# Scores of two head pairs issued together, key tile by key tile, in the first and last pass of a causal attention and expert kernel

## The chip, the cores and the metric

One Trainium2 chip, all eight of its cores. Two cores share one batch of four: both work on the whole sequence of 512 tokens for what every token needs, and each finishes the 256 tokens that are its own. The time is device microseconds of the slowest core; the kernel before takes 225.76 us, the median of three runs (225.69 to 225.84).

## The reference

A block of three stages on `x` of 4 x 512 x 128, float32:

```
x = x + 0.5 * ffn(layernorm(x))     # first block
x = x + attn(layernorm(x))          # cosine similarity, softmax, times x, plus x
x = x + 0.5 * ffn(layernorm(x))     # second block

ffn(x): x = x + mla_attention(rmsnorm(x))   # 16 heads of 8, latent keys and values of 64, RoPE, causal
        x = x + moe(rmsnorm(x))             # 4 experts of 512 hidden units, one chosen by argmax
```

The change lies in `mla_attention`: scores q·k over a causal mask, softmax over the keys, times v.

## The kernel before, in words

**Three passes.** A pass is one `ffn` over 256 queries. Passes 0 and 1 are the two halves of the queries of the first block, pass 2 is the second block for the core's own 256 tokens (every second token, so that both cores have the same causal work). `ITEM_OF` says to which block a pass belongs, `FIRST_TILE` its first query tile.

**Heads.** Sixteen heads are held as four groups of four heads; a group has two pairs. In `qs` and `ks` each head of a group has its own 32 rows (`rows_of`), so a score matmul contracts 32 rows and uses a quarter of TensorE's rows; the four heads of a group use four different quarters.

**Maxima, then scores.** For each group `max_unit` (L1128) first computes q·k with queries on the partitions, VectorE (`maxima`, L1374) masks it and takes each row's maximum, `split_max` cuts the maximum into two parts, TensorE turns them (`T_MAX`), and VectorE adds them into `qs` (`shift_queries`, L1401). Then `score_unit` (L1145) computes k·q with keys on the partitions, already shifted by the maximum, ScalarE takes the exponential into `pT` (`exponential`, L749), GpSimd clears what lies after the diagonal (`future_keys` in passes 0 and 1, `later_keys` in pass 2), and TensorE multiplies `pT` by the values (`SUM`, L989). A score unit is one pair of heads and some key tiles: `PAIR_UNITS` gives pass 0 one unit per pair (key tiles 0 and 1), pass 1 two, pass 2 two (key tiles 3, 1 and 0, then key tile 2). So pass 0 has 8 score units, pass 2 has 16; "score 0" to "score 15" below are these, and "maximum 0" to "maximum 15" the units of `max_unit`.

**Banks.** Score and maximum units share three double banks of the accumulator memory, `score0` to `score2`, each one half per head of a pair. `score_banks` deals them out in rotation, in the order of the schedule. A unit waits in `take_pair` until the reader of the unit before it in the same double bank is done: VectorE for a maximum, ScalarE's exponential for a score. Other stages use the small banks `work`.

**The order.** Every engine walks one list, `SCHEDULE`, which `schedule` makes from the string `MERGE`: each letter takes the next event of one stream (`m` maxima, `t` the splitting and turning of them, `s` scores, `p` the products with the values, `e` the experts, and so on). It is an order written out by hand; nothing reorders it at run time, and each engine does its part of the events in that order. `OWN` is 34 matmuls (L865, L866) that work out the experts' outputs for tokens that did not choose them; in the list it stands after maximum 7 of pass 0 and before the first maximum of pass 1.

**Filler.** `WARM` names events before which TensorE runs matmuls whose result nobody reads (`keep_warm`, L1116). `T_MAX2` of pass 0 has 21 of them.

Of the kernel before, what the change touches and what calls it, by code (L numbers as in the profile page):

```python
# [18 lines left out]
F32R = mybir.dt.float32r  # L19
# [5 lines left out]
P = 128  # L25
# [14 lines left out]
GROUP = NPAIR // NG  # L40
# [4 lines left out]
OWN = QUERIES[1]  # L45
# [58 lines left out]
PER_GROUP = tuple(len(units) for units in GROUP_UNITS)  # L104
N_SCORE = tuple(NG * n for n in PER_GROUP)

# [3 lines left out]
def first_query(item, kt):  # L110

    return max(0, kt - FIRST_TILE[item]) * DIAGONAL[item]
# [33 lines left out]
def events_of(stream, item):  # L146
# [8 lines left out]
    elif stream == "s":  # L155
        values = [] if item and ITEM_OF[item] == ITEM_OF[item - 1] else [("work", "V", ITEM_OF[item])]
        names = values + [("score", unit) for unit in range(N_SCORE[item])]
# [26 lines left out]
ff1fffq650qfq8f7qsgggumggmtgg3tmmsgmsmtmm2mpmmmmmmmmmmmtmmm4tstssttstmttpssttppsstspssttpsscpspcsscp  # L184
spscscspsspcppoccpeecoeeeeeeeepeeeeeceeecceeeeceeceeceeeececcceeoeoeeeeceeeeeeeeceeeeeeeceeeeeeeeeee
eefrfrfrffffffffffffqfqfqfqfgsfgggummggmmtmggmmumtmmmmsmmmsststpstmsstptssstssppspssspppppcccccoccce
ecoeeeeeeeeeceeeeeeceeeeeeeeeeeeeeee
# [3 lines left out]
def schedule():  # L191
# [6 lines left out]
    return out  # L198
# [24 lines left out]
def work_banks():  # L223
# [25 lines left out]
    ('work', 'CENTER', 0): 2, ('work', 'LATENT', 0): 2, ('work', 'T_Z', 0): 8, ('work', 'LATENT_W', 0): 4,  # L249
    ('work', 'V', 0): 4, ('work', 'PUT_Q0', 0): 9, ('max', 3, 1): 3, ('max', 6, 1): 5,  # L250
    ('work', 'T_MAX2', 0): 21, ('work', 'HIDDEN0', 1): 4, ('work', 'RROW', 1): 15, ('work', 'DOTS0', 1): 4,
    ('work', 'LATENT', 1): 3, ('work', 'T_OWN', 1): 9, ('work', 'Q', 1): 5, ('work', 'K', 1): 4,
    ('work', 'PUT_K0', 1): 9, ('max', 0, 2): 1, ('work', 'T_OUT1', 2): 3, ('work', 'T_O', 2): 3,
    ('work', 'WO', 2): 1, ('work', 'T_X2', 2): 2, ('work', 'LOGIT', 2): 2, ('work', 'T_OH', 2): 4,
    ('work', 'HIDDEN0', 2): 1, ('max', 8, 1): 5, ('max', 10, 1): 4, ('work', 'SUM21', 2): 3,
    ('max', 14, 2): 1, ('score', 3, 1): 1}
# [9 lines left out]
def program(nc, x_in, out, w):  # L266
    ctx = ExitStack()
    with ctx:
# [241 lines left out]
        def scores(item, what, unit):  # L510

            return SCORE_AT[what, unit, item]
# [344 lines left out]
        def _(pe):  # L857
# [822 lines left out]
```

## Time and profile before

| what | value |
|---|---|
| median of three runs | 225.76 us |
| the profiled execution's own time | 227.11 us |
| its span on the slowest core, core 0 | 225.3 us |
| spans of the eight cores | 222.3 to 225.3 us |
| mean granted TensorE clock, core 0 (eight cores) | 0.83 (0.83 to 0.86) |
| TensorE matmul busy | 194.9 us, 87% |
| VectorE busy | 119.1 us, 53% |
| ScalarE busy | 92.4 us, 41% |
| GpSimd busy | 48.9 us, 22% |
| score matmuls (L1159) | 160, 18.7 us busy |
| maximum matmuls (L1142) | 96, 17.8 us busy |

Times inside a trace count from the span's start on core 0. Pass 0 has its scores between 32 and 76 us, pass 1 between 77 and 90 us, pass 2 between 173 and 193 us. The granted clock is given as a share of full speed: 1.00 is 2.4 GHz and 0.50 is 1.2 GHz.

### The profile page before, as it was taken

How to read it: one execution, taken by the hardware profiler on the slowest of the kernel's cores; microseconds unless marked ns; L12 is line 12 of the kernel's file. 1: busy time of each engine (PE TensorE's matmuls, PEld its weight loads, DVE VectorE, ACT ScalarE, POOL GpSimd, SP SyncE). 2: the span in 40 equal slices, each digit the busy share in tenths (PEclk: the TensorE clock that was granted, in tenths of full speed). 3: DMA queues.
4: the chain of work that ended last, by engine and by line, in shares of the span. 5: the costliest groups of instructions: out<-in, count | busy, mean ns of one | idle time of the engine just before them, and what ended most of it. 6: DMA issues, size and time to landing. Idle time of an engine off the chain costs nothing.

```text
span 225.3 us, 3755 instructions; the slowest of 8 cores (222.3 to 225.3 us)
## 1 busy us (share of the span) xinstructions
PE 194.9 (87%) x1343; PEld 129.4 (57%) x1353; DVE 119.1 (53%) x455; ACT 92.4 (41%) x166; POOL 48.9 (22%) x123
## 2 busy tenths in 40 slices
PE   3995789959598899999999979798896789998995
PEld 1643346623245556599899636564473456545994
DVE  5259489397996433413531315669598831126100
ACT  3040876000014899555455264123711435422451
POOL 6760004040013255200200110140000437510000
PEclk9999985785769999699999999888866555588888
DMA  2696000000000000000000000000000000000000
GB/s 60 123 251 209 0 3 0 0 0 4 0 0 0 3 0 1 3 3 0 0 3 1 3 0 0 0 0 0 3 0 1 0 3 0 4 0 0 0 3 23
DMA packets 3738, 3.97 MB, mean 18 GB/s; under 512 B 1540, under 2 KB 3208, under 8 KB 3464
## 3 DMA queue, kind: packets, MB, share of 16 engines
q1 hardware_dynamic: 3720, 3.74, 6.4%
q8 instruction: 11, 0.18, 0.3%
q14 instruction: 7, 0.06, 0.1%
HBM read 3.60 MB, written 0.13 MB: 17 GB/s over the span
## 4 chain that ended last, share of the span: by engine, by line
PE 66%; DVE 20%; ACT 6%; issue 4%; POOL 2%; DMA 1%; DVEq 0%; ACTq 0%
PE score L1176 11%; PE work L989 8%; PE work L1119 8%; DVE score L1384 7%; PE score L1159 5%; PE score L1142 3%; PE work L865 3%; PE work L895 3%; PE score L1119 2%; PE work L904 2%; PE work L886 2%; PE work L923 2%; PE work L872 2%; PE work L897 2%; PE work L896 2%
## 5 line engine op out<-in xcount | busy, mean ns | idle before, releaser
L762 ACT ACTIVATE pT<-score 128x768 f32<-128x768 f32 (+2 forms) x40 | 30.7, 849 | 46.0 <-PE score L1159 46.0
L1119 PE MATMUL work<-mask_q,ident_b 128*128 128x512 bf16 x96 | 30.3, 452 | 3.9 <-DVE rope_b_k L1360 2.1
L1176 PE MATMUL score<-w,hid 128*128 128x128 f32 x192 | 31.6, 290 | 0.1
L1384 DVE CUSTOM_DVE_ANT_0 score<-score,mask_q 128x128 f32<-128x128 f32 (+3 forms) x64 | 29.2, 522 | 4.6 <-PE score L1142 4.5
L1176 PEld LDWEIGHTS score<-w,hid 128*128 128x128 f32 x192 | 26.7, 201 | 0.8 <-ACT hid L853 0.5
L853 ACT ACTIVATE hid<-work,b 128x256 f32<-128x256 f32 x38 | 18.0, 475 | 17.3 <-PE work L897 17.3
L632 POOL TENSOR_SCALAR_AFFINE_SELECT pT<-pT 128x256 f32<-128x256 f32 x32 | 12.1, 407 | 53.4 <-ACT pT L762 53.4
L1142 PE MATMUL score<-ks,qs 32*128 32x256 f32 (+3 forms) x96 | 17.8, 507 | 5.6 <-DVE row_max L1384 4.9
L989 PE MATMUL work<-pT,v 128*32 128x256 f32 (+3 forms) x320 | 21.2, 410 | 0.6 <-DVE qs L1406 0.3
L1159 PE MATMUL score<-qs,ks 32*128 32x256 f32 (+3 forms) x160 | 18.7, 375 | 3.4 <-DVE row_max L1384 1.8
L1119 PEld LDWEIGHTS work<-mask_q,ident_b 128*128 128x128 bf16 x101 | 11.1, 117 | 15.5 <-issue 7.9
L1384 DVE CUSTOM_DVE_ANT_0 score<-score,own_mask 128x512 f32<-128x512 f32 (+1 forms) x32 | 16.8, 589 | 5.8 <-PE score L1142 5.7
L652 POOL TENSOR_TENSOR pT<-pT,own_keep 128x128 int32<-128x128 int32 (+1 forms) x24 | 12.4, 549 | 33.2 <-ACT pT L762 33.2
L1159 PEld LDWEIGHTS score<-qs,ks 32*128 32x128 f32 x160 | 13.1, 242 | 10.0 <-issue 4.8
L1142 PEld LDWEIGHTS score<-ks,qs 32*128 32x128 f32 x96 | 8.5, 229 | 14.5 <-DVE row_max L1384 8.6
L989 PEld LDWEIGHTS work<-pT,v 128*32 128x32 f32 x320 | 10.4, 134 | 8.5 <-issue 3.9
L895 PE MATMUL work<-xe,w 128*128 128x256 f32 x38 | 14.4, 379 | 1.0 <-DVE xe_low L1486 0.9
L1384 DVE DVE_READ_ACCUMULATOR2_ANT row_max<- 128x1 f32 x96 | 13.3, 138 | 0.0
L1119 PE MATMUL score<-mask_q,ident_b 128*128 128x512 bf16 x33 | 10.8, 466 | 1.9 <-DVE row_max L1384 1.8
L1486 DVE SCALAR_TENSOR_TENSOR xe<-chosen,n2T_high 128x256 fp32r<-128x256 bf16 x12 | 5.1, 423 | 11.9 <-PE work L897 7.6
L897 PE MATMUL work<-xe,w 128*128 128x256 f32 x38 | 11.0, 291 | 0.0
L896 PE MATMUL work<-xe_low,w 128*128 128x256 f32 x38 | 11.0, 290 | 0.0
(244 smaller groups left out, 301.4 us busy)
## 6 DMA issues: line engine op xcount, KB each, us to landing
hid<-in_W1T SPq DMA_DIRECT2D x1, 1024.0 KB
w<-in_W2T SPq DMA_DIRECT2D x1, 1024.0 KB, 10.6
x_rows<-in_x SPq DMA_DIRECT2D x1, 256.0 KB, 3.0
cos<-in_cos SPq DMA_DIRECT2D x1, 256.0 KB, 4.3
sin<-in_sin SPq DMA_DIRECT2D x1, 256.0 KB, 4.4
own_cos<-in_own_cos SPq DMA_DIRECT2D x1, 128.0 KB, 9.9
own_sin<-in_own_sin SPq DMA_DIRECT2D x1, 128.0 KB, 9.8
pick_own<-in_pick_own SPq DMA_DIRECT2D x1, 128.0 KB, 8.9
```

The source lines that it names most:

```text
L652: ins = pool.tensor_tensor(bits, bits, own_keep[:, 0:n, :].rearrange("p n q -> p (n q)").unsqueeze(1).to_broadcast([P, 2, n * STEP]), ALU. ...
L762: nc.scalar.activation(dst, src, ACT.Exp, scale=SCALE).then_inc(sc_free[i].sem, 1)
L853: nc.scalar.activation(hid[:, c % 4, 0:OWN], W[i][:, 0:OWN], ACT.Relu, bias=b1[:, c:c + 1])\
L895: pe.matmul(bank[:, 0:cols], high, x_high, start=True, stop=False)
L896: pe.matmul(bank[:, 0:cols], high, x_low, start=False, stop=False)
L897: return pe.matmul(bank[:, 0:cols], low, x_high, start=False, stop=True)
L989: last = pe.matmul(bank[32 * j:32 * j + 32, q0:q0 + seen], v[:, col:col + 32], pT[:, g % 2, j, at:at + seen], start=(kt == 0 and g % 2 == ...
L1119: pe.matmul(bank[:, :], ident_b[:, :], mask_q[:, :], start=True, stop=True)
L1142: last = pe.matmul(SC[i][:, j, to:to + cols], q_rows[:, (first + qt) * P:(first + qt + 1) * P], k_rows[:, 0:cols], start=True, stop=True)
L1159: last = pe.matmul(SC[i][:, j, at:at + seen], k_rows[:, k0:k0 + P], q_rows[:, base + q0:base + OWN], start=True, stop=True)
L1176: last = pe.matmul(accum_y[:, t * P:(t + 1) * P], hid[:, c % 4, t * P:(t + 1) * P], w2[:, c, :], start=False, stop=(c == NCH - 1 and t == ...
L1384: ins = V_.tensor_tensor_reduce(SC[i][:, j, to:to + cols], SC[i][:, j, to:to + cols], masks[:, T - cols:T], 1.0, LOWEST, ALU.add, ALU.max, ...
```

## The change

`TOGETHER` marks passes 0 and 2. In them one event of the stream of scores, `scores`, stands for both pairs of a group; in the string `MERGE` the letter of the second of each two is gone, and the list made from it holds both events one after the other at the place of the first. TensorE handles both in one call, `score_units`: it takes both double banks first, and then issues the matmuls key tile by key tile, both pairs within a key tile, instead of one pair after the other. The number, size and filler of the matmuls are the same, and so are the values of `WARM` (its entries only stand in another order). Pass 1 is as before. The other engines still do one unit at a time, but at the new places in the list, and the rotation of the double banks follows the new order.

```
+TOGETHER = (True, False, True)
-        names = values + [("score", unit) for unit in range(N_SCORE[item])]
+        names = values + [("scores", unit) for unit in range(0, N_SCORE[item], GROUP if TOGETHER[item] else 1)]
 (in schedule)
-    return out
+    return [each for what, k, item in out
+            for each in ([("score", k + i, item) for i in range(GROUP if TOGETHER[item] else 1)] if what == "scores" else [(what, k, item)])]

-            def score_unit(item, unit):
+            def score_units(item, unit):
                 g, u = divmod(unit, PER_GROUP[item])
-                i, k = scores(item, "score", unit)
-                base = FIRST_TILE[item] * P
-                take_pair(i, k)
-                keep_warm(("score", unit, item), SC[i][:, 0, :])
+                base, units = FIRST_TILE[item] * P, range(u, u + (GROUP if TOGETHER[item] else 1))
+                banks = [scores(item, "score", unit + n) for n in range(len(units))]
+                for n, (i, k) in enumerate(banks):
+                    take_pair(i, k)
+                    keep_warm(("score", unit + n, item), SC[i][:, 0, :])
                 if u == 0:
                     pe.wait_ge(*read_out(item, f"T_MAX{g}"))
-                for pair, kt, at in GROUP_UNITS[item][u]:
-                    ...
-                last.then_inc(sc_full[i].sem, 1)
+                for tiles in zip(*(GROUP_UNITS[item][v] for v in units)):
+                    for (i, _), (pair, kt, at) in zip(banks, tiles):
+                        ...
+                        if kt == GROUP_UNITS[item][u][-1][1]:
+                            last.then_inc(sc_full[i].sem, 1)
```

Order of events around the change, before and after (`Sn` is the double bank dealt to the event):

```
pass 0  before: max 2 S2, max 3 S0, score 0 S1, PUT_K3, max 4 S2, score 1 S0, max 5 S1, max 6 S2, max 7 S0, OWN
        after:  max 2 S2, max 3 S0, score 0 S1, score 1 S2, PUT_K3, max 4 S0, max 5 S1, max 6 S2, max 7 S0, OWN
        before: max 12 S1, max 13 S2, max 14 S0 (of pass 1), score 2 S1, T_MAX2, score 3 S2, score 4 S0, T_MAX3, score 5 S1
        after:  max 12 S1, max 13 S2, max 14 S0 (of pass 1), score 2 S1, score 3 S2, T_MAX2, score 4 S0, score 5 S1, T_MAX3
pass 2  before: score 0 S0, max 12 S1, max 13 S2, max 14 S0, score 1 S1, score 2 S2, score 3 S0, T_MAX1, SUM00,
                score 4 S1, max 15 S2, score 5 S0, score 6 S1, T_MAX2, SUM01, score 7 S2, ...
                score 12 S1, T_OUT0, score 13 S2, score 14 S0, score 15 S1, SUM20
        after:  score 0 S0, score 1 S1, max 12 S2, max 13 S0, max 14 S1, score 2 S2, score 3 S0, T_MAX1, SUM00,
                score 4 S1, score 5 S2, max 15 S0, score 6 S1, score 7 S2, T_MAX2, SUM01, ...
                score 12 S1, score 13 S2, T_OUT0, score 14 S0, score 15 S1, SUM20
```

## Rows read from the trace of the kernel before

**Rows 1.** Page: TensorE's busy time, and the chain that ended last by engine.

```profile
PE 194.9 (87%) x1343; PEld 129.4 (57%) x1353; DVE 119.1 (53%) x455; ACT 92.4 (41%) x166; POOL 48.9 (22%) x123
...
PE 66%; DVE 20%; ACT 6%; issue 4%; POOL 2%; DMA 1%; DVEq 0%; ACTq 0%
```

**Rows 2.** Chain in order of time, first scores: start us, us, engine line.

```profile
32.56 0.69 PE score L1159 x4
33.25 1.15 PE work L923 x2
...
36.59 0.98 PE score L1142 x5
37.57 5.98 PE work L865 x32
```

**Rows 3.** Timeline of VectorE there: start, length, engine, line, operation.

```profile
33.73 0.14 DVE L1384 DVE_READ_ACCUMULATOR2_ANT row_max<- 128x1 f32 x1
...
36.40 0.14 DVE L1384 DVE_READ_ACCUMULATOR2_ANT row_max<- 128x1 f32 x1
```

**Rows 4.** Timeline of TensorE there.

```profile
34.33 0.79 PE L1142 MATMUL score<-ks,qs 32*128 32x128 f32 x4
```

**Rows 5.** Timeline of VectorE, 61 to 70 us.

```profile
61.69 0.14 DVE L1384 DVE_READ_ACCUMULATOR2_ANT row_max<- 128x1 f32 x1
...
62.72 0.14 DVE L1384 DVE_READ_ACCUMULATOR2_ANT row_max<- 128x1 f32 x1
...
68.06 0.17 DVE L1399 TENSOR_TENSOR max_parts<-row_max,max_parts 128x8 f32<-128x8 f32 x1
```

**Rows 6.** Timeline of TensorE, 60 to 70 us.

```profile
61.88 0.69 PE L1159 MATMUL score<-qs,ks 32*128 32x256 f32 x4 [0.53 <-DVE row_max L1384]
...
64.19 4.88 PE L1119 MATMUL work<-mask_q,ident_b 128*128 128x512 bf16 x17 [0.22 <-issue]
68.90 0.38 PE L913 MATMUL work<-ident,max_parts 128*128 128x128 f32 x2
```

**Rows 7.** Stretches: busy us of each engine, then TensorE's granted clock.

```profile
37.50:42.40 4.90, 4.90 (x26) 3.74 (x25) 3.05 (x20) 1.11 (x1) 0.91 (x6) 0.50 0.00 0
42.40:43.60 1.20, 1.20 (x11) 0.95 (x10) 0.00 (x0) 0.00 (x0) 0.00 (x0) 1.00 0.00 0
62.50:66.30 3.80, 3.58 (x10) 1.34 (x10) 3.77 (x10) 0.81 (x1) 0.77 (x2) 0.50 0.00 0
66.30:69.00 2.70, 2.70 (x14) 1.32 (x13) 1.90 (x3) 0.00 (x0) 0.00 (x0) 1.00 0.00 0
172.20:196.00 23.80, 20.78 (x186) 12.72 (x191) 10.35 (x40) 10.78 (x17) 12.14 (x24) 0.50 0.00 1
```

**Rows 8.** Timeline of TensorE, 70 to 74 us: one unit alone, two in a row.

```profile
70.63 0.44 PE L1159 MATMUL score<-qs,ks 32*128 32x256 f32 x4
...
73.01 0.46 PE L1159 MATMUL score<-qs,ks 32*128 32x256 f32 x8
```

**Rows 9.** Timeline of VectorE in the last pass.

```profile
174.02 0.14 DVE L1384 DVE_READ_ACCUMULATOR2_ANT row_max<- 128x1 f32 x1
...
175.05 0.70 DVE L1384 CUSTOM_DVE_ANT_0 score<-score,own_mask 128x512 f32<-128x512 f32 x1
```

**Rows 10.** Timeline of TensorE in the last pass.

```profile
173.44 1.01 PE L1159 MATMUL score<-qs,ks 32*128 32x64 f32 x6 [0.72 <-DVE row_max L1384]
...
183.99 0.48 PE L1159 MATMUL score<-qs,ks 32*128 32x128 f32 x2 [0.95 <-ACT pT L762]
...
188.28 2.36 PE L989 MATMUL work<-pT,v 128*32 128x256 f32 x32
...
193.16 4.01 PE L989 MATMUL work<-pT,v 128*32 128x256 f32 x64
```

**Rows 11.** Timeline of ScalarE in the last pass.

```profile
182.91 2.21 ACT L762 ACTIVATE pT<-score 128x1024 f32<-128x1024 f32 x3 [3.45 <-PE score L1159]
...
191.68 1.02 ACT L762 ACTIVATE pT<-score 128x1024 f32<-128x1024 f32 x1 [0.53 <-PE score L1159]
```

More of the change, by code:

```diff
@@ L248 @@
 WARM = {
[L249 to L256, printed above, removed]
+    ('work', 'CENTER', 0): 2, ('work', 'LATENT', 0): 2, ('work', 'LATENT_W', 0): 4, ('work', 'PUT_Q0', 0): 9,
+    ('work', 'T_MAX2', 0): 21, ('work', 'T_Z', 0): 8, ('work', 'V', 0): 4, ('max', 10, 1): 4,
+    ('max', 3, 1): 3, ('max', 6, 1): 5, ('max', 8, 1): 5, ('score', 3, 1): 1, ('work', 'DOTS0', 1): 4,
+    ('work', 'HIDDEN0', 1): 4, ('work', 'K', 1): 4, ('work', 'LATENT', 1): 3, ('work', 'PUT_K0', 1): 9,
+    ('work', 'Q', 1): 5, ('work', 'RROW', 1): 15, ('work', 'T_OWN', 1): 9, ('max', 0, 2): 1,
+    ('max', 14, 2): 1, ('work', 'HIDDEN0', 2): 1, ('work', 'LOGIT', 2): 2, ('work', 'SUM21', 2): 3,
+    ('work', 'T_O', 2): 3, ('work', 'T_OH', 2): 4, ('work', 'T_OUT1', 2): 3, ('work', 'T_X2', 2): 2,
+    ('work', 'WO', 2): 1}
 WORK_AT = work_banks()
@@ L1143, in max_unit @@
                 last.then_inc(sc_full[i].sem, 1)
-            def score_unit(item, unit):
+            def score_units(item, unit):
                 g, u = divmod(unit, PER_GROUP[item])
-                i, k = scores(item, "score", unit)
-                base = FIRST_TILE[item] * P
-                take_pair(i, k)
-                keep_warm(("score", unit, item), SC[i][:, 0, :])
+                base, units = FIRST_TILE[item] * P, range(u, u + (GROUP if TOGETHER[item] else 1))
[3 more added lines that the diff above has]
+                    keep_warm(("score", unit + n, item), SC[i][:, 0, :])
                 if u == 0:
                     pe.wait_ge(*read_out(item, f"T_MAX{g}"))
-                for pair, kt, at in GROUP_UNITS[item][u]:
-                    k0, q0, p = kt * P, first_query(item, kt), 2 * g + pair
-                    seen = OWN - q0
-                    for j in range(2):
-                        q_rows, k_rows = [stack[rows_of(p, j), p // GROUP, :].bitcast(F32R) for stack in (qs[ITEM_OF[item]], ks)]
-                        last = pe.matmul(SC[i][:, j, at:at + seen], k_rows[:, k0:k0 + P], q_rows[:, base + q0:base + OWN], start=True, stop=True)
-                last.then_inc(sc_full[i].sem, 1)
+                for tiles in zip(*(GROUP_UNITS[item][v] for v in units)):
+                    for (i, _), (pair, kt, at) in zip(banks, tiles):
+                        k0, q0, p = kt * P, first_query(item, kt), 2 * g + pair
+                        seen = OWN - q0
+                        for j in range(2):
+                            q_rows, k_rows = [stack[rows_of(p, j), p // GROUP, :].bitcast(F32R) for stack in (qs[ITEM_OF[item]], ks)]
+                            last = pe.matmul(SC[i][:, j, at:at + seen], k_rows[:, k0:k0 + P], q_rows[:, base + q0:base + OWN], start=True, stop=True)
+                        if kt == GROUP_UNITS[item][u][-1][1]:
+                            last.then_inc(sc_full[i].sem, 1)
             def own_values(item):
@@ L1192, in _ @@
                 elif what == "score":
-                    score_unit(item, k)
+                    if not TOGETHER[item] or k % GROUP == 0:
+                        score_units(item, k)
                 elif what == "max":
```

8 lines of the change are left out of this document (4 added, 4 removed).

## The prediction, made before the changed kernel ran

> **What bounds the kernel now.** I read the page first. TensorE is busy 87% of the span and owns 66% of the chain that ended last, VectorE 20%, ScalarE 6% [rows 1]. That alone would speak for any edit that packs matmuls closer, so the next question is what stands on the chain where the change works. I followed the chain in order of time through the three places where scores are issued, and then the timelines of TensorE, VectorE and ScalarE there, for the event that ended each wait.
>
> In pass 0 the chain runs through scores twice. The first time it is score 0 (32.56), the matmuls of `PUT_K3`, maxima 6 and 7, and `OWN` from 37.57 on [rows 2]. The second time it is score 2 at 61.88, which waited for VectorE, and behind it the 21 filler matmuls (17 of them in one row of 4.88 us) up to `T_MAX2` at 68.90 [rows 6]. VectorE had the input of `T_MAX2` ready at 68.06 + 0.17 = 68.23 [rows 5], so the filler and not VectorE sets this point. In the last pass TensorE waits for VectorE ahead of score 0 (0.72 us) and for ScalarE ahead of score 6 (0.95 us) [rows 10]. At each of these places a score unit is late because a double bank is not yet read out. The stream of columns itself is not what it waits for.
>
> **The change part by part.** It adds and removes no instruction, so each part is a matter of when.
>
> *The packing itself.* It buys little. Where two score units already stand side by side and both banks are free, eight matmuls take 0.46 us, against 0.44 us for four [rows 8]: the four heads overlap already in the old order. What the new order saves is the second unit's time where the two stood apart: 0.44 to 0.69 us in pass 0 [rows 6, 8], up to 1.01 us for the three key tiles of the last pass [rows 10]. It counts only where that second unit was on the chain; I count this inside the sums below.
>
> *First place, scores 0 and 1.* `take_pair` now wants both banks before the first matmul. Bank S2 belongs to maximum 2, which VectorE ends at 33.73 + 0.14 = 33.87 [rows 3]. So score 0 starts at about 33.92 where it started at 32.56 [rows 2]. Queued behind it are `PUT_K3`, maxima 4 to 7 and `OWN`. In the old order maximum 4 (34.33 [rows 4]) followed score 0 by 1.77 us, with `PUT_K3` between them; now it comes at 35.69, 1.36 later. Its VectorE part ended at 36.40 + 0.14 = 36.54 [rows 3] and now ends at 37.90. Maximum 7 is dealt S0 after maximum 4, so it cannot start before 37.95. Maxima 6 and 7 together took 0.98 from 36.59 to `OWN` at 37.57 [rows 2], one unit alone takes 0.79 [rows 4]; so `OWN` starts near 38.74 instead of 37.57: +1.17 us. Score 1, no longer in the way behind maximum 4, is already in this sum. `OWN` hides nothing, because VectorE's next maximum needs TensorE after it. What it can do is give half back: its first 4.90 us had the clock at 0.50 with 26 matmuls, the next 1.20 us at 1.00 with 11 [rows 7], 0.19 against 0.11 us for one. If the clock rises at the same time as before, 1.17 us fewer of slow work cost 1.17 x 0.11 / 0.19, about 0.65. Bounds 0.6 and 1.2; below that only if VectorE's maxima of pass 1 had been waiting, which they do not after `OWN`.
>
> *Second place, scores 2 and 3.* Score 2 waited for maximum 12 (VectorE ends it at 61.69 + 0.14 = 61.83) and now also waits for maximum 13, ended at 62.72 + 0.14 = 62.86 [rows 5]: +1.03 us, exactly on the chain. Score 3 moves from behind `T_MAX2` to ahead of the filler, overlapping score 2, and frees nothing on the chain, since VectorE adds the turned maxima into `qs` meanwhile. The filler is the same 21. At 0.50 one takes about 0.4 us (ten matmuls in 3.80), at 1.00 half of it (14 in 2.70) [rows 7]. If the clock rises at 66.30 as before, `T_MAX2` is late by half of what the filler is; if it rises later by as much as the work, by all of it. With the first place that is (0.65 + 1.03) / 2 = 0.8, or 1.17 + 1.03 = 2.2. I take the middle, 1.5, because the eight cores' clocks rise at different points of the work and the slowest core counts. Beyond `T_MAX2` the rest of pass 0 goes by VectorE's steps between the turned maxima and keeps its length.
>
> *Last pass.* Score 0 now waits for the bank of maximum 10, ended at 174.02 + 0.14 = 174.16 [rows 9], and starts at 174.2 where it was 173.44: +0.77. Maximum 12 stands behind both scores, and VectorE, which had started it at 175.05 hardly after its last [rows 9], sits idle as long. In exchange score 1 is no longer behind maximum 14, its exponential comes early, and `SUM00` stops waiting for it. I take +0.3 at `SUM00`, between 0 and 0.77. Scores 6 and 7 now go together and want the bank of exponential 5. A large exponential takes 1.02 us [rows 11]; the run of three from 182.91 [rows 11] reaches the end of its second at 184.95. So score 6 goes from 183.99 [rows 10] to 185.0, +1.0, and `T_MAX2` and `SUM01` stand behind it. Later pairs (10 and 11, 12 and 13) each wait for the later of two banks and give back a second unit's time, so this holds at about +0.9 at `SUM10` (188.28 [rows 10]). At the end, exponential 12 (191.68 + 1.02 = 192.70 [rows 11]) is 0.9 later, scores 14 and 15 both wait for it until 193.6, and the sums that started at 193.16 [rows 10] start near 194.0: +0.8. Bounds 0.3 (the first wait alone, the rest given back) and 1.2.
>
> *A rule to weigh.* The exponentials and the masked maxima read 1024 and 512 columns from these banks in 1.02 and 0.70 us [rows 9, 11], longer than the matmuls that fill them when both pairs stand ready (0.46 [rows 8]).
>
> The Trainium skill, TensorEngine Tiling, section "PSUM Bottleneck", says that tiling speeds up TensorE but not the read-out of the accumulators, which can become the bound. The trace agrees at the waits above. The other way, TensorE: Matmul & The Clock Gate, section "Part 3: Packing small matmuls — row/col tiling", gives 3.07x for four 32-row tiles; by it every pair of units would cost little more than one, which is the first rival below.
>
> **The sum.** 1.5 + 0.8 = 2.3 us. The profiled execution took 227.11 us, with a span of 225.3 us and 1.8 us around it; it becomes 229.4. The median of the runs is 1.35 below the profiled one, so 225.76 + 2.3 = 228.1 us.
>
> **The rivals.** *Faster: TensorE is the bound and the packing pays.* For it: 87% busy, and score matmuls on the chain. Against it: rows 8, and the waits. If the second units' time came off the chain (0.69 in the first place, 1.01 twice in the last pass) and the new waits cost nothing, 225.76 - 2.7 = 223.1. It decides if a bank's reader is already done when the first pair is ready, that is, if score 2 starts before 62.8. Chance 0.10.
>
> *Slower: the granted clock rises later.* It rose at 42.40 and at 66.30 in this trace, and only near 196 in the last pass, whose 24 us at 0.50 hold 20.8 us of TensorE work [rows 7]. In each case it had long runs of matmuls just before. The change puts a wait and a later start there. If at 66.30 it stays at 0.50, all 21 filler matmuls cost 0.4: 8.4 against the 6.4 from 62.50 to 68.90 [rows 6, 7], so 2.0 more on top of 2.2, and with the last pass 5.0: 230.8. With the first place's half given back all the same, 1.68 + 2.0 + 0.8 = 4.5: 230.3, which I take as this rival's time. It decides where a rise that stood at 66.30 comes after the last filler matmul. Chance 0.18.
>
> *Nothing measurable.* The first wait is halved by `OWN`, the second by the filler, and the last pass comes out even, as its pairs give back what they wait: 0.8 and a gain of 0.7 there, near 225.9. Chance 0.07.
>
> *The change does not do what it says*: the pairs would still not overlap because only one bank comes free at a time. `take_pair` excludes it; the wait is ahead of both.
>
> **How the numbers follow.** The forecast with its own range (226.3 to 229.6) has 0.65, the late clock 0.18, the gain 0.10, nothing 0.07. A difference under 0.2% (0.45 us) can't be told from none here. Slower: 0.65 and 0.18, of which 0.01 falls within 0.2%, so 0.82; same 0.07 and that 0.01: 0.08; faster 0.10. For 8 in 10 the range goes from 226.0, leaving out the gain and nearly all of "nothing", to 230.4, which takes in one late rise.
>
> **What would show it.** Score 0 of pass 0 starts right after VectorE's read-out of maximum 2, `OWN` 0.6 to 1.2 later than before; score 2 a microsecond later and in one row of eight with score 3; `T_MAX2` 0.8 to 2.2 later; score 0 of the last pass after maximum 10, score 6 after exponential 5, the closing sums about 0.8 later relative to the pass's start. The prediction is wrong if `T_MAX2` keeps its distance from the start of pass 0, if VectorE has no gap ahead of maximum 12, or if the last pass's stretch at 0.50 gets shorter by a clock that rises early.

## The result and the profile after

The changed kernel takes 226.6 us (median of 10 runs, 226.26 to 227.08) where the kernel before took 225.76 beside it (10 runs, 224.87 to 225.99). The ratio is 1.0046, with a 95% interval of 1.0032 to 1.006. So it is slower, by 225.76 x 0.0046 = 1.04 us. The forecast said 228.1, slower by 2.3, and 226.0 to 230.4 for eight in ten. 226.6 lies in that range, near its lower end. Direction and most waits were right and the size was wrong by more than a factor of two. Ratios and means over executions leave out, here and below, executions in which one half of the chip ran at a lower clock than the other, and ratios go by means, so they can differ a little from the quotient of the medians.

Before stages are compared, one thing about the trace that the prediction was made from. The kernel before was run again, unchanged. Three views of span and mean granted TensorE clock by core follow: the first trace of before,

```profile
core 7: 223.8 us, clock 0.844
```

the same kernel run again,

```profile
core 2: 224.2 us, clock 0.869
core 7: 220.7 us, clock 0.892
```

and the changed kernel.

```profile
core 4: 221.4 us, clock 0.900
core 7: 225.0 us, clock 0.879
```

In the first trace every stretch from 138 or 139 us on that stands at 1.00 in all the others stands at 0.81, on all eight cores. That belongs to the execution: no other trace of this study has it. All stage lengths of "before" from here on are therefore from the second run of it. Core 2 is its slowest core, core 7 the slowest of after.

The page of the kernel before, run again, and then the page of after: TensorE's busy time, and the chain by engine (they answer to [rows 1]).

```profile
PE 193.0 (86%) x1353; PEld 126.8 (57%) x1353; DVE 119.2 (53%) x455; ACT 92.4 (41%) x166; POOL 48.9 (22%) x123
...
PE 61%; DVE 23%; ACT 6%; issue 3%; POOL 3%; DMA 1%; DVEq 0%; ACTq 0%; POOLq 0%
```

```profile
PE 187.4 (83%) x1353; PEld 122.3 (54%) x1353; DVE 119.2 (53%) x455; ACT 92.0 (41%) x166; POOL 52.1 (23%) x123
...
PE 59%; DVE 23%; ACT 9%; issue 4%; POOL 2%; DMA 1%; DVEq 0%; ACTq 0%; POOLq 0%
```

The count of matmuls is the same, TensorE is busy 5.6 us less (work that stood at half clock before and no longer does, and rows that overlap), and the span is longer. ScalarE's share of the chain went from 6% to 9%; the exponentials into `pT`, for which the joint waits now ask, went from 2% to 4% of it.

Timeline of TensorE in pass 0 of after, core 7: start, length, engine, line, output and inputs, and in brackets the idle time ahead and what ended it (it answers to [rows 2, 4, 6, 8]).

```profile
34.04 0.45 PE L1165 MATMUL score<-qs,ks 32*128 32x256 f32 x8 [1.50 <-DVE row_max L1392]
34.43 0.73 PE L927 MATMUL work<-parts,put_at_k 128*128 128x512 f32 x2
35.26 0.62 PE L1146 MATMUL score<-ks,qs 32*128 32x128 f32 x8
36.76 1.26 PE L1146 MATMUL score<-ks,qs 32*128 32x128 f32 x8 [0.88 <-ACT ks L809]
37.95 2.33 PE L869 MATMUL work<-w,idle_b 128*24 128x128 f32 x10
...
63.34 0.69 PE L1165 MATMUL score<-qs,ks 32*128 32x256 f32 x8 [1.61 <-DVE row_max L1392]
63.97 5.99 PE L1123 MATMUL work<-mask_q,ident_b 128*128 128x512 bf16 x21
69.80 0.38 PE L917 MATMUL work<-ident,max_parts 128*128 128x128 f32 x2
70.78 0.45 PE L1165 MATMUL score<-qs,ks 32*128 32x256 f32 x8 [0.60 <-DVE qs L1414]
```

Timeline of VectorE of after, core 7, at the same places and in the last pass (it answers to [rows 3, 5, 9]).

```profile
33.80 0.14 DVE L1392 DVE_READ_ACCUMULATOR2_ANT row_max<- 128x1 f32 x1
...
63.09 0.15 DVE L1392 DVE_READ_ACCUMULATOR2_ANT row_max<- 128x1 f32 x1
...
175.23 0.70 DVE L1392 CUSTOM_DVE_ANT_0 score<-score,own_mask 128x512 f32<-128x512 f32 x1 [0.89 <-PE score L1146]
```

The eight score matmuls of a pair do go out as one row, 0.45 us for two units. But the row begins only when VectorE has read out the second bank: 33.80 + 0.14 = 33.94, then 34.04; 63.09 + 0.15 = 63.24, then 63.34. TensorE has stood idle for 1.50 and 1.61 us by then.

Timeline of TensorE in the last pass: the kernel before, run again, core 7, and then after, core 7 (they answer to [rows 10]).

```profile
170.76 1.01 PE L1159 MATMUL score<-qs,ks 32*128 32x64 f32 x6 [0.91 <-DVE row_max L1384]
...
181.30 0.47 PE L1159 MATMUL score<-qs,ks 32*128 32x128 f32 x2 [0.95 <-ACT pT L762]
...
185.59 2.36 PE L989 MATMUL work<-pT,v 128*32 128x256 f32 x32
...
190.47 4.14 PE L989 MATMUL work<-pT,v 128*32 128x256 f32 x64
```

```profile
173.67 1.02 PE L1165 MATMUL score<-qs,ks 32*128 32x64 f32 x12 [1.72 <-DVE row_max L1392]
...
184.90 0.33 PE L1165 MATMUL score<-qs,ks 32*128 32x128 f32 x4 [2.03 <-ACT pT L766]
...
188.47 0.48 PE L1165 MATMUL score<-qs,ks 32*128 32x128 f32 x4 [0.63 <-ACT pT L766]
188.88 2.36 PE L993 MATMUL work<-pT,v 128*32 128x256 f32 x32
...
193.87 4.50 PE L993 MATMUL work<-pT,v 128*32 128x256 f32 x64
```

Twelve matmuls take what six took (1.02 against 1.01). The wait ahead of score 0 grew from 0.91 to 1.72 us, the wait for ScalarE ahead of score 6 from 0.95 to 2.03. Measured from score 0, score 6 comes 11.23 us later (before: 10.54), the sum at 188.88 comes 15.21 later (14.83), and the closing sums 20.20 later (19.71).

**Where the time went, as a mean over the eight cores of one trace each.** `PUT_Q0` is the first marker, then `T_MAX2` of pass 0, `SUM10`, the first expert matmul, the start of the last pass's maxima 2, and the end.

| stretch | before | after | difference |
|---|---|---|---|
| first `PUT` to `T_MAX2` | 42.55 | 45.29 | +2.74 |
| `T_MAX2` to `SUM10` | 3.32 | 3.04 | -0.28 |
| `SUM10` to the first expert matmul | 23.03 | 22.30 | -0.73 |
| from there to maximum 2 of the last pass | 63.19 | 63.16 | -0.03 |
| maximum 2 to the end | 64.70 | 64.27 | -0.43 |
| end of the span | 221.58 | 222.94 | +1.36 |

The stretches add up to +1.27 and the first `PUT` itself is 0.08 later; the ends differ by +1.36, the timed runs by +1.04. So pass 0 alone loses more than the whole kernel does, and 1.5 us of it come back behind `T_MAX2`, where I had expected 0.8 more to be lost.

How far such a mean of one trace can be trusted is seen where pass 0 is the same: in the five traces whose pass 0 is that of the kernel before, `T_MAX2` stands 42.42 to 43.55 us behind the first `PUT`; in the four with the order of after, 45.13 to 45.41. The loss of 2.7 stands clear of this, a difference of 1 us at `T_MAX2` between two single traces does not.

### The profile page after: what moved, and what is told of

Its sections match the earlier page's. It is cut to its first block, busy times and chain, and to the rows that moved or that the text cites. A ratio compares the mean times of both kernels' runs of the same rounds, so it can differ in the third digit from the quotient of the medians.

```text
span 225.0 us, 3769 instructions; the slowest of 8 cores (221.3 to 225.0 us)
## 1 busy us (share of the span) xinstructions
PE 187.4 (83%) x1353; PEld 122.3 (54%) x1353; DVE 119.2 (53%) x455; ACT 92.0 (41%) x166; POOL 52.1 (23%) x123
## 4 chain that ended last, share of the span: by engine, by line
PE 59%; DVE 23%; ACT 9%; issue 4%; POOL 2%; DMA 1%; DVEq 0%; ACTq 0%; POOLq 0%
PE score L1183 10%; DVE score L1392 8%; PE work L993 8%; PE work L1123 6%; PE score L1165 5%; ACT pT L766 4%; PE work L869 3%; PE work L890 2%; PE work L899 2%; PE score L1146 2%; PE work L908 2%; PE score L1123 2%; PE work L927 2%; PE work L901 2%; PE work L900 2%
## 5 line engine op out<-in xcount | busy, mean ns | idle before, releaser
L1123 PE MATMUL work<-mask_q,ident_b 128*128 128x512 bf16 x101 | 29.5, 430 | 3.1 <-DVE rope_b_k L1368 2.2
L1183 PE MATMUL score<-w,hid 128*128 128x128 f32 x192 | 30.3, 280 | 0.2
L636 POOL TENSOR_SCALAR_AFFINE_SELECT pT<-pT 128x256 f32<-128x256 f32 x32 | 15.1, 503 | 50.7 <-ACT pT L766 50.7
L1183 PEld LDWEIGHTS score<-w,hid 128*128 128x128 f32 x192 | 25.1, 190 | 0.9 <-ACT hid L857 0.8
L1146 PE MATMUL score<-ks,qs 32*128 32x256 f32 (+3 forms) x96 | 16.9, 485 | 6.8 <-DVE row_max L1392 5.1
L1165 PE MATMUL score<-qs,ks 32*128 32x256 f32 (+3 forms) x160 | 14.0, 379 | 9.4 <-DVE row_max L1392 5.2
L1123 PEld LDWEIGHTS work<-mask_q,ident_b 128*128 128x128 bf16 x101 | 10.6, 112 | 14.7 <-issue 4.0
L1165 PEld LDWEIGHTS score<-qs,ks 32*128 32x128 f32 x160 | 9.8, 242 | 15.1 <-issue 12.9
L899 PE MATMUL work<-xe,w 128*128 128x256 f32 x38 | 13.8, 364 | 1.1 <-DVE xe_low L1494 1.0
L1123 PE MATMUL score<-mask_q,ident_b 128*128 128x512 bf16 x38 | 12.2, 456 | 1.7 <-DVE row_max L1392 1.6
L901 PE MATMUL work<-xe,w 128*128 128x256 f32 x38 | 10.7, 280 | 0.0
```

Of the source, the lines that this page charges most:

```text
L636: ins = pool.affine_select(out=tile, in_=tile, compare_op=ALU.is_ge, fill=0.0, base=0, pattern=[[0, tile.shape[1]], [1, P]], channel_multi ...
L899: pe.matmul(bank[:, 0:cols], high, x_high, start=True, stop=False)
L901: return pe.matmul(bank[:, 0:cols], low, x_high, start=False, stop=True)
L1123: pe.matmul(bank[:, :], ident_b[:, :], mask_q[:, :], start=True, stop=True)
L1146: last = pe.matmul(SC[i][:, j, to:to + cols], q_rows[:, (first + qt) * P:(first + qt + 1) * P], k_rows[:, 0:cols], start=True, stop=True)
L1165: last = pe.matmul(SC[i][:, j, at:at + seen], k_rows[:, k0:k0 + P], q_rows[:, base + q0:base + OWN], start=True, stop=True)
```

## The experiments

All medians are of the slowest core, each ratio is to the kernel before on the same chip, 95% interval in brackets. In the edits, `PAIRED` takes the place of `TOGETHER`: it lists the pairs that go together, as (pass, first unit), and `MERGE` has the order that belongs to it.

**Each pass alone.** First the kernel before once more, with no edit:

> The kernel before once more, unchanged, for a second trace of it. The first trace of it granted TensorE 0.81 from 139 us on, the trace of the changed kernel 1.00 there. If that level belongs to the execution and not to the kernel, this trace shows 1.00 in the experts' stretches too, and the same 225.8 us within 1; the stretches after pass 0 can then be compared with the changed kernel's. If the change itself lifted the level, this trace shows 0.81 again.

It took 225.87 us in its one run. Then pass 0 alone:

```
-TOGETHER = (True, False, True)
+PAIRED = {(0, 0), (0, 2), (0, 4), (0, 6)}
```

> The change in pass 0 alone (scores 0/1, 2/3, 4/5, 6/7 together), the last pass as before. Theory A, the new waits of pass 0 cost and the last pass gives some of it back: T_MAX2 of pass 0 some 2.9 us later in the mean over the cores as in the changed kernel, time +1.5 to +2.5 us. Theory B, pass 0's delay is absorbed behind it by the filler and the clock, and the loss is the last pass's: within 0.4 us of before.

226.41 us, 1.0040 [1.0022, 1.0059]: +0.9 us, between the two expectations. And the last pass alone:

```
-TOGETHER = (True, False, True)
+PAIRED = {(2, 0), (2, 2), (2, 4), (2, 6), (2, 8), (2, 10), (2, 12), (2, 14)}
```

> The change in the last pass alone, pass 0 as before. Theory A: -0.5 to -1.5 us against before, since T_MAX2 keeps its place (66 to 69 us by core) and four heads side by side save more than the later start of score 0 (+0.77) and of score 6 (+1.0) costs. Theory B: +0.8 us, as forecast for this pass.

224.91 us, 0.9971 [0.9949, 0.9993]. Pass 0 alone has the whole loss: `T_MAX2` 45.13 us after the first `PUT` in the mean, as in after (45.29) and not as before (42.55). The change in the last pass, for which I had forecast +0.8, is a gain by itself, of 0.65 us on the slowest core. That is in the range of theory A; the saving by four heads side by side, which theory A gives as its reason, is not shown by it, as is told under "Where it is given back". The two don't add: with pass 0 changed, changing the last pass too gives no more (226.6 against 226.41, intervals overlapping).

**Order, joint wait or packing.** After's order of events, with each unit again taking its own bank just ahead of its own four matmuls:

```
-                base, units = FIRST_TILE[item] * P, range(u, u + (GROUP if TOGETHER[item] else 1))
+                base, units = FIRST_TILE[item] * P, range(u, u + 1)
 ...
-                    if not TOGETHER[item] or k % GROUP == 0:
-                        score_units(item, k)
+                    score_units(item, k)
```

> The changed kernel's order of events and banks, but each score unit again waits for its own bank alone and issues its matmuls by itself, pair by pair. If the joint wait is what costs (the forecast's mechanism), this wins it back: score 0 of pass 0 starts at 32.5 and not at 33.9, score 2 a microsecond earlier, and the time is 1 to 2 us under the changed kernel's. If the place in the order is what costs (score 1 ahead of PUT_K3 and maximum 4, score 3 ahead of the filler), it is as slow as the changed kernel, +0.8 us against before.

226.26 us, 1.0038 [1.0015, 1.0061]; `T_MAX2` at 45.33. Timeline of TensorE, core 5 of that kernel:

```profile
62.89 0.69 PE L1165 MATMUL score<-qs,ks 32*128 32x256 f32 x4 [0.53 <-DVE row_max L1391]
63.92 0.69 PE L1165 MATMUL score<-qs,ks 32*128 32x256 f32 x4 [0.34 <-DVE row_max L1391]
64.54 6.38 PE L1123 MATMUL work<-mask_q,ident_b 128*128 128x512 bf16 x21
70.75 0.38 PE L917 MATMUL work<-ident,max_parts 128*128 128x128 f32 x2
```

Score 2 now starts a microsecond ahead of score 3, but the filler stands behind score 3 on the same queue and `T_MAX2` behind the filler, so the early start reaches nobody. The other place is alike: score 0 is back at 7.48 us after the first `PUT` (after: 8.83), yet `OWN` follows it by 5.67 instead of 4.39 us, because score 1 waits ahead of `PUT_K3` and maximum 4. The place of the second unit in TensorE's queue is enough for the loss. The joint wait is not needed for it. The Trainium skill, TensorE: Matmul & The Clock Gate, section "Part 2: What happens when you issue a matmul", says that only weight loads are pulled ahead and that "The MATMULs themselves stay in program order"; these rows agree, with 0.34 us of waiting ahead of score 3 and 21 ready filler matmuls behind it.

The opposite: after's order and its joint wait, but the matmuls pair by pair.

```
-                for tiles in zip(*(GROUP_UNITS[item][v] for v in units)):
-                    for (i, _), (pair, kt, at) in zip(banks, tiles):
+                for (i, _), v in zip(banks, units):
+                    for pair, kt, at in GROUP_UNITS[item][v]:
```

> The changed kernel's order of events and its joint wait for both double banks, but the matmuls pair by pair instead of key tile by key tile. If the interleaving by key tile buys next to nothing (forecast: rows 8, two units side by side take 0.46 us either way), this is the changed kernel's time within 0.3 us, +0.8 to +1.1 against before. If the interleaving matters, this is 0.5 or more slower than the changed kernel, and score 0 to SUM00 of the last pass is 6.5 and not 6.16.

227.04 us, 1.0075 [1.0049, 1.0101]. Its stage lengths are those of after: 45.41 to `T_MAX2`, 6.16 from score 0 to the first sum of the last pass, as there. The median is 0.44 above after's and the intervals overlap. So issuing key tile by key tile shows nothing in any stage. The median missed what was expected (within 0.3 us of after's), but the mean of the eight spans is 223.36 us against after's 223.33; a gain by the order of the matmuls is not shown.

**The two places of pass 0.** Scores 0 and 1 together, all else as before:

```
 pass 0  score 0 S1, score 1 S2, PUT_K3, max 4 S0, ...   score 2, T_MAX2, score 3, ... (as before)
```

> Only scores 0 and 1 of pass 0 go together (at the place of score 0); all else as before. If the delay of pass 0 is the sum of two waits (forecast: OWN +1.17, half of it given back), OWN starts at 38.1 instead of 36.8 in the mean over the cores and T_MAX2 is 0.6 to 1.5 later; time +0.3 to +1.0. Rival, the first wait is absorbed by OWN and the filler: T_MAX2 within 0.4 of before.

227.03 us, 1.0048 [1.0016, 1.0081]; `T_MAX2` at 44.38, +1.83. And scores 2 and 3 together, both ahead of the filler, all else as before:

```
 pass 0  score 0, PUT_K3, ... (as before)   score 2 S1, score 3 S2, [21 filler] T_MAX2, ...
```

> Only scores 2 and 3 of pass 0 go together (at the place of score 2, ahead of the filler); all else as before. Sum of two waits: score 2 1.0 later than VectorE's maxima allow before, T_MAX2 1.0 to 1.7 later, and T_MAX2 to SUM10 0.28 shorter (3.04 against 3.32), as in the changed kernel; time +0.3 to +1.0. Rival, the whole 2.9 us of the changed kernel at T_MAX2 come from a clock that rises one step later, which needs both waits: T_MAX2 here within 1 of before.

225.36 us, 0.9996 [0.9967, 1.0025]; `T_MAX2` at 44.21, +1.66. Alone each costs about 1.7 us at `T_MAX2` in its one trace, both together 2.6. In the total the first costs 1 us, the second nothing, where +0.3 to +1.0 was expected of both. The two intervals still share 0.1%.

The granted clock of the two traces shows a difference behind `T_MAX2`. With the second pair, five of the eight cores (1 to 4 and 6) stay at 1.00 from 68 to 170 us; with the first pair only core 5 does (68 to 164), and six have a stretch at 0.50 near 90 us and another near 162, as in the kernel before. `SUM10` to the experts takes 21.7 without the first of these and 23.05 with it. The two slowest cores of the first pair's trace (1 and 3, 225.3 us) have a third one near 208 us as well. Six cores of the second pair's trace (1 to 4, 6 and 7) have one at 204 to 206 us, but its slowest, core 5, has not.

**Packing without the early place.** All four pairs of pass 0 together, but at the place of their *second* unit:

```
 pass 0  max 2 S2, max 3 S0, PUT_K3, max 4, score 0, score 1, max 5, ...   [21 filler] T_MAX2, score 2, score 3, ...
```

> The four score pairs of pass 0 go together at the place of each second score instead of each first; last pass as before. If what costs in pass 0 is the place in TensorE's queue and not the packing, score 0 and 1 stand behind maximum 4, score 2 and 3 behind the filler, the filler starts right after maximum 14, T_MAX2 is at or before its old place (mean 67.3, down to 66.3), and the time is -1.0 to 0 against before. If packing two pairs costs by itself, it is as slow as pass 0 alone was, +0.9.

224.65 us, 0.9959 [0.9933, 0.9986]. Timeline of TensorE, core 3 of that kernel:

```profile
60.21 4.71 PE L1123 MATMUL work<-mask_q,ident_b 128*128 128x512 bf16 x21
...
67.45 0.44 PE L917 MATMUL work<-ident,max_parts 128*128 128x128 f32 x2 [2.54 <-DVE max_parts L1407]
67.82 0.45 PE L1165 MATMUL score<-qs,ks 32*128 32x256 f32 x8
```

With the same packing and with joint waits at the new places the kernel beats both. At the second place the filler starts without waiting for any score, is done 2.54 us before VectorE has the input of `T_MAX2`, and `T_MAX2` waits for VectorE. So neither the packing nor a joint wait as such makes the loss. At the first place little is won: `OWN` starts 12.95 us after the first `PUT` in the mean, 0.92 later than before, where after has +1.19. Nor is it shown that the earlier filler is the gain: `T_MAX2`, expected at or before its old place, is at 43.34 here and at 42.61 to 43.32 in the three other traces with this pass 0, within the spread of the kernel before, and four cores of this trace (0, 1, 4 and 5) stay at 1.00 from 67 to 162 us and take 21.8 us from `SUM10` to the experts against 23.05.

**A delay by itself.** The kernel before, with six more filler matmuls ahead of `T_MAX2`:

```
-    ('work', 'T_MAX2', 0): 21,
+    ('work', 'T_MAX2', 0): 27,
```

> The kernel before with 27 filler matmuls ahead of T_MAX2 instead of 21: nothing but a delay of 6 x 0.21 = 1.3 us at T_MAX2, at full clock. Theory of the clock: what comes after T_MAX2 doesn't keep its length; with T_MAX2 later against the steps of the clock the stretch to the first expert shortens by up to 1.4 (the stretch at 0.50 near 88 to 91 us goes), so less than the 1.3 us arrive at the end: +0.2 to +0.9. Forecast's step, everything after T_MAX2 keeps its length: +1.3 us.

225.47 us, 0.9999 [0.9974, 1.0025]. `T_MAX2` came 1.25 us later in the mean (43.80), and the mean end of the span in this trace 0.10 us *earlier* (221.48). Neither expectation held, not +0.2 to +0.9 and not +1.3: a delay of more than a microsecond on the path of pass 0 did not reach the slowest core, and the interval leaves room for 0.6 us at most. Over the kernel's executions the mean core ends 0.39 us later (the table below), so there it was given back for the greater part and not in full. The six matmuls are work for TensorE as well as delay; what a bare delay would do was not run. This is the experiment on which my sum falls.

**Where it is given back.** The same stretches in windows: length, then busy us of TensorE's matmuls and weight loads, VectorE, ScalarE and GpSimd, then the granted clock. The stretches are maximum 2 to score 0, to the last score, to the first expert matmul, to the end. Before, run again, its slowest core 2 (the end is cut at 206.60 and 210.00):

```profile
158.55:172.74 14.19, 10.80 (x51) 7.11 (x51) 11.77 (x44) 4.74 (x11) 0.00 (x0) 0.75 0.01 2
172.74:192.23 19.49, 17.64 (x145) 10.90 (x145) 9.12 (x36) 9.20 (x14) 9.41 (x19) 0.50 0.01 1
192.23:205.85 13.62, 11.84 (x106) 5.92 (x104) 4.78 (x22) 3.37 (x8) 4.37 (x8) 0.85 0.00 1
...
206.60:210.00 3.40, 3.40 (x16) 2.94 (x16) 0.00 (x0) 1.31 (x3) 0.00 (x0) 0.50 0.00 0
```

After, its slowest core 7:

```profile
158.61:173.67 15.06, 10.78 (x51) 7.07 (x51) 12.58 (x48) 4.77 (x11) 0.00 (x0) 0.73 0.01 2
173.67:193.46 19.79, 14.55 (x143) 8.39 (x144) 7.93 (x32) 9.26 (x15) 9.35 (x19) 0.59 0.01 1
193.46:208.06 14.60, 12.81 (x105) 6.77 (x105) 4.81 (x23) 3.13 (x8) 4.40 (x8) 0.79 0.00 1
208.06:225.00 16.94, 14.05 (x113) 13.34 (x113) 2.56 (x7) 7.51 (x16) 0.00 (x0) 1.00 0.03 9
```

Before's core 2 has a stretch at 0.50 (1.2 GHz) from 206.60 to 210.00, in the dense expert matmuls of the end. Cores 0, 2 and 4 of that trace have one there. A core with it takes 18.31 us from the first expert matmul to the end, a core without it 16.9, so the stretch costs 1.4 us, and core 2, which has it, is the one that counts. No core of after has one at that place. The slowest core of after pays elsewhere: its clock rises to 1.00 (2.4 GHz) only at 199.7, and the third stretch takes 14.60 instead of 13.62.

Two cores at equal clock up to the last pass show what the pass itself does. Before, run again, core 7:

```profile
156.43:170.76 14.33, 10.86 (x52) 7.09 (x52) 11.79 (x44) 4.75 (x11) 0.00 (x0) 0.74 0.01 2
170.76:190.24 19.48, 17.64 (x145) 10.86 (x145) 9.12 (x36) 9.20 (x14) 9.41 (x19) 0.50 0.00 1
190.24:203.67 13.43, 11.64 (x106) 5.82 (x104) 4.79 (x22) 3.38 (x8) 4.36 (x8) 0.86 0.00 1
203.67:220.70 17.03, 14.06 (x113) 13.36 (x113) 2.57 (x7) 7.49 (x16) 0.00 (x0) 1.00 0.03 9
```

The last pass changed alone, core 0:

```profile
156.32:171.45 15.13, 10.85 (x51) 7.09 (x51) 12.58 (x48) 4.75 (x11) 0.00 (x0) 0.73 0.01 2
171.45:191.65 20.20, 14.52 (x144) 8.61 (x145) 7.98 (x32) 9.25 (x15) 9.34 (x19) 0.53 0.00 1
191.65:204.21 12.56, 9.93 (x105) 5.31 (x106) 4.78 (x22) 3.11 (x8) 4.40 (x8) 1.00 0.01 1
204.21:221.10 16.89, 14.05 (x113) 13.34 (x113) 2.55 (x7) 7.47 (x16) 0.00 (x0) 1.00 0.03 9
```

Score 0 is 0.80 later and the last score 0.72 more: +1.52 us. Here TensorE's busy time in the second stretch fell from 17.64 to 14.52 us. Then the clock rises at 190.5 where it rose at 193.9, and the third stretch is 0.87 shorter, the last 0.14. What is left is +0.51.

Of this kernel's cores only one, core 7, has the slow stretch of the end; before, three have it. Core 7 is the slowest, with a mean granted clock of 0.878, and the profiled execution (225.74 us) is one of the two slowest of twelve. In eight of the twelve the slowest core has 0.885 to 0.893; in 28 executions of the kernel before beside them it has 0.861 to 0.877. So I read the usual execution as having the stretch not on its slowest core. That makes a rival for the gain of the last pass alone: the pass is not faster, the change only moves that stretch off the slowest cores. To test this, the stretch was taken away by other means: three more filler matmuls ahead of `HIDDEN0` in the kernel before.

```
-    ('work', 'HIDDEN0', 2): 1,
+    ('work', 'HIDDEN0', 2): 4,
```

> The kernel before with four filler matmuls instead of one ahead of the first expert matmul of the last pass, where TensorE waits for VectorE anyway. Theory: the cores that set the time of the kernel before lose 1.4 us to a stretch at 0.50 near 206 to 209 us; with more matmuls just ahead of it the clock stays at 1.00 there, first expert matmul to the end is 16.9 us on all cores instead of 18.3 on the slow ones, and the time falls by 0.8 to 1.4 us with no change to the scores. If the stretch at 0.50 has another cause, the time stays within 0.3.

224.53 us, 0.9958 [0.9935, 0.9981]: -0.42%, 0.95 us, within what was expected. Window of its slowest core 6 over the dense start of the experts, to be held against before's last row above:

```profile
206.60:210.00 3.40, 3.40 (x28) 3.19 (x28) 0.76 (x2) 1.92 (x5) 0.00 (x0) 1.00 0.00 0
```

28 matmuls at 1.00 where before had 16 at 0.50. No core of this trace has the slow stretch there. Then the last pass together, on top of it:

> The change in the last pass alone, with four filler matmuls instead of one ahead of the first expert matmul of the last pass. If the pass itself is longer and its gain was the missing slow stretch near 206 us, this loses against tail_filler: -0.2 to -0.7 us against the kernel before where tail_filler had -0.95. If the pass itself got shorter, the gains add: -1.3 to -1.9 us.

225.17 us, 0.9998 [0.9962, 1.0034], where 0.2 to 0.7 us under the kernel before was expected; no core has the slow stretch at the end here either (the longest end is 17.07 us). With the stretch gone in both kernels, the change in the last pass no longer gains: 0.9998 against 0.9958, on another chip, with intervals that overlap. From maximum 2 to the end the traces have 64.60 against 63.94 in the mean. The mean ends (222.29 against 220.90) differ by more, but 0.9 of that is `T_MAX2` of a pass 0 that is the same in both (43.55 against 42.65). The table below has the same comparison three times, over many executions.

**Combinations.** Late places in pass 0, with the last pass together; the same with the filler; and late places with the filler alone:

> Pass 0's pairs together at the place of each second score, the last pass's pairs together as in the change. If the two parts are independent (late placement alone -0.9, last pass alone -0.65), -1.5 us; if both gain by avoiding the same slow stretches of the clock, no more than the better one, -0.6 to -0.9.

> As late_p0_joint_p2, with four filler matmuls instead of one ahead of the first expert matmul of the last pass. If the stretch at 0.50 near 206 us is what still sets the slowest core, another -0.5 to -1; if the last pass's pairs already removed it (none in 8 cores of the changed kernel), no difference to late_p0_joint_p2.

> Pass 0's pairs together at the place of each second score, last pass as before, with four filler matmuls ahead of its first expert matmul. If the late placement's gain (-0.9 us) was the slow stretch near 206 us as well, -0.7 to -1.1 us, as tail_filler alone; if it is a gain of its own, -1.5 us or more.

They gave 224.8 us, 0.9988 [0.9957, 1.0019]; 224.98 us, 0.9972 [0.9952, 0.9992]; and 224.2 us, 0.9950 [0.9918, 0.9982]. The first was a miss. Were the two gains independent, -0.41% and -0.29% would have made -1.5 us, and it was -0.3, less than the -0.6 of the other theory too. The filler on top of it changed little, as was expected if the last pass's pairs had already removed the stretch. The last, with the last pass left as it was, is the fastest kernel of the study, 1.1 us under the kernel before, at the edge of what was expected if both gains are the same stretch and short of the 1.5 of two gains. Its interval holds that of the filler alone, so the filler's 0.42% is shown, and what the late place adds to it is not.

**The mean core beside the slowest.** Each execution lists the spans of all eight cores. Their mean, over the executions of a kernel, less that of the kernel before on the same chip, in us, with twice its standard error:

| kernel | slowest core, ratio | mean of the eight spans |
|---|---|---|
| pass 0 alone | 1.0040 | +1.85 ± 0.29 |
| last pass alone | 0.9971 | +0.21 ± 0.34 |
| after's order, own waits | 1.0038 | +1.31 ± 0.28 |
| after's order, pair by pair | 1.0075 | +1.59 ± 0.29 |
| first pair | 1.0048 | +1.44 ± 0.40 |
| second pair | 0.9996 | +0.61 ± 0.28 |
| six more filler | 0.9999 | +0.39 ± 0.37 |
| late places | 0.9959 | -0.88 ± 0.30 |
| late places, last pass | 0.9988 | -0.21 ± 0.33 |
| end filler | 0.9958 | -0.41 ± 0.31 |
| end filler, last pass | 0.9998 | +0.51 ± 0.31 |
| late places, end filler | 0.9950 | -0.76 ± 0.41 |
| late places, end filler, last pass | 0.9972 | -0.06 ± 0.26 |

The last pass together, added to a kernel, makes the mean core slower by 0.7 to 0.9 us three times: with late places (-0.88 to -0.21), with the end filler (-0.41 to +0.51) and with both (-0.76 to -0.06). Alone, where it also takes the slow stretch off some cores, the mean core gains nothing (+0.21) while the slowest gains 0.65. So the change costs time in the last pass, and its gain alone was the moved stretch. And neither pair of pass 0 is free on the mean core, though the first costs it more.

The changed kernel itself has a mean of 223.33 us over its ten executions; the spans of the kernel before beside it are not on record, but in the other comparisons that is at 221.60 to 221.79. So after stands where pass 0 alone stands (223.48), and its last pass adds nothing. The traces agree with this: with pass 0 alone six of the eight cores (1 to 5 and 7) have the slow stretch of the end, with both passes none has.

## Why the prediction was right in its sign and wrong in its size

**Right, by the rows.** Score 0 starts after the read-out of maximum 2, forecast 1.36 late, measured 8.83 - 7.48 = 1.35. `OWN` was to come 1.17 later; it came 1.19 later in the mean. Score 2 waits for maximum 13, with score 3 in the same row. VectorE has its gap ahead of maximum 12 (0.89 us). Score 0 of the last pass is +0.80 on two cores at equal clock (forecast +0.77). The first sum there comes 6.16 instead of 6.50 after it, so +0.46 in all (forecast +0.3, bounds 0 and 0.77). That packing as such buys nothing was right too: eight matmuls in 0.45, twelve in 1.02, and the second unit's time was not on the chain. The Trainium skill's page TensorE: Matmul & The Clock Gate, section "Part 3: Packing small matmuls — row/col tiling", by which the pairs would gain, is borne out in the row (twelve matmuls in the time of six) and not in the time: the row waits for its banks.

**Wrong, the term of pass 0.** I took 1.5, bounds 0.8 and 2.2; it was 2.74. Its parts, as means: `OWN` +1.19; `OWN` with the maximum behind it +0.15 (6.29 to 6.44); from there to score 2 +1.29 (17.35 to 18.64; forecast 1.03); from score 2 to `T_MAX2` +0.12 (6.88 to 7.00). The waits had nearly the size that I gave them. What failed is the step "If the clock rises at the same time as before, 1.17 us fewer of slow work cost 1.17 x 0.11 / 0.19, about 0.65" (the product is 0.68), and the same halving at the filler. The clock did not rise at the same time as before. It rose later by as much as the work: inside `OWN` 17.5 us after the first `PUT` where it was 16.1, ahead of `T_MAX2` 42.7 where it was 40.0, as means over the cores of the two traces. So neither `OWN` nor the filler gave anything back; they grew a little. The upper bound was the sum of the waits, and it too was 0.5 short.

**Wrong, and this is the larger step: adding the terms up.** "Beyond `T_MAX2` the rest of pass 0 goes by VectorE's steps between the turned maxima and keeps its length" was wrong by 0.28 within pass 0, and the sum 1.5 + 0.8 took it further, to the whole kernel. Between `SUM10` and the experts, all eight cores before have a stretch at 0.50 that costs 1.4 us (23.05 against 21.7). In after it comes earlier on four cores (0, 1, 4, 7), which take 22.56, and three cores (2, 5, 6) stay at 1.00 from 70 to 171 us. These three also take 13.1 us from maximum 2 to score 0 of the last pass, where the other five take 15.1 and the kernel before 14.3. The filler experiment shows that this kind of giving back needs no change of order at all: +1.25 at `T_MAX2`, nothing on the slowest core and +0.39 on the mean core at the end.

**Wrong, the term of the last pass.** Forecast +0.8, with bounds 0.3 and 1.2, at the closing sums. The waits were there and cost more (+1.52 at the last score on equal cores). But I followed them only up to the sums and let the rest stand. Behind them the clock rises 3.4 us earlier, which gives back 1.0, and the stretch at 0.50 near 206 us moves off the slowest cores, worth 1.4 us for a core that had it. Where few cores or none have that stretch to lose, +0.7 to +0.9 is what the mean core shows, close to the forecast; that is luck, two errors of about 0.7 and 1.0 against each other. I had named "the last pass's stretch at 0.50 gets shorter by a clock that rises early" as a sign that the prediction is wrong; it is what happened, on cores 1, 3 and 4 of after (12.56 us from the last score to the experts, before 13.4) and on cores 0 to 3 of the kernel with the last pass changed alone.

**The rivals.** "The granted clock rises later" came in part: ahead of `T_MAX2` it rose 2.7 us later in the mean, but on no core behind the last filler matmul, where I had put the price of this rival, and in the last pass it rose later on one core alone, the slowest of after (199.7 against 196.3). "Nothing measurable" had the mechanism that worked, a loss in pass 0 against gains behind it, though at other places than I put it; 1.04 us is over the 0.45 that can be told from none. What stays open is why the first pair's delay reaches the slowest core (+0.48%) and the second pair's, of about the same size at `T_MAX2`, does not, and why the mean core loses 1.44 us by the one and 0.61 by the other. The clock of the two traces differs as told there; that is a description of one execution each, and no experiment moved those stretches alone.

## What to carry to other kernels

To issue two units together means that the second one moves ahead of everything that stood between them on an in-order queue, and if its buffer is freed late, all of that waits. Here the pair did better at the place of its second unit (0.9959) than at that of its first (1.0040). Check in the trace first whether neighbours overlap already (eight matmuls in 0.46 us against four in 0.44): then there is nothing to gain from packing and only the waits remain. And where the profile shows stretches at half clock, don't carry a delay to the end by adding: ask which later stretch moves, on which core, and whether a few filler matmuls ahead of a dense part (three of them, -0.42%) do more than the reordering. Where the time is that of the slowest core, look at the mean core beside it: it tells a cost from a stretch that only changed its place.

## What the runs showed of the hardware

Two things that I had not expected. One execution of the kernel before ran its fast stretches at 0.81 from 138 or 139 us on, on all cores, and no later execution that was profiled did. It cost little: from the first expert matmul to maximum 2 of the last pass the cores took 64.9 us where they take 63.2, as means, and the execution as a whole 227.11 us, 0.6% over the median. The Trainium skill, TensorE: Matmul & The Clock Gate, section "Part 1: The HAM clock gate", tells of a limit at 13/16 of the clock once three cores of a die run dense matmuls; here all eight ran the same program each time, and 0.81 showed in one trace of sixteen. Of 286 further executions whose mean clocks are on record, none has all eight cores below 0.875, where that one has 0.830 to 0.859. What was measured decides here: the usual level of this kernel's fast stretches is 1.00.

And one program's eight cores, with equal work, differ by 4.1 us in span in one trace (220.1 to 224.2). They enter the stretches at half clock at different points of the work, and the time that is measured is that of the core on which one of them fell worst.
